# Output biases added by VectorE, half sums for the retention's means, and counts in fp32r

## What was changed

- Linear attention: the product of ones and bias is gone; VectorE adds the bias to `h`, in two halves, between its steps of the first projection.
- Mixture: the table of chosen experts, the triangular matrix and the ones are fp32r; ScalarE makes the copy of the triangular matrix.
- Retention: the product of ones and bias is gone; VectorE adds the bias to the first 12 tiles of `h` in batch 0 and to the other tiles in threes after their normalisation. VectorE sums the two channel halves of the outputs and of the squares, and TensorE multiplies each sum once. The order of VectorE's steps around it changes, and all but the first tile's gathers move from the stage ahead into the retention.

```diff
@@ linear attention
                 for k in range(KC):
-                    pe.matmul(ps[0:CHUNK, RING + t % RING, 0:D], x_s[:, t % RING, k, :], w_o[:, k, :], start=(k == 0), stop=False)
-                pe.matmul(ps[0:CHUNK, RING + t % RING, 0:D], ones[0:1, :], b_o[0:1, :], start=False, stop=True).then_inc(o_mult, 1)
+                    mm = pe.matmul(ps[0:CHUNK, RING + t % RING, 0:D], x_s[:, t % RING, k, :], w_o[:, k, :],
+                                   start=(k == 0), stop=(k == KC - 1))
+                mm.then_inc(o_mult, 1)
...
                 if n >= 1:
                     sum_q(n - 1)
+                if n < 2:
+                    half = h[:, NT // 2 * n:NT // 2 * (n + 1), :]
+                    v.tensor_tensor(half, half, b_o[:].unsqueeze(1).broadcast_to([CHUNK, NT // 2, D]), ALU.add).then_inc(bias_added, 1)
...
@@ mixture
-                pe.matmul(ps[0:CHUNK, GL, COUNT_AT:COUNT_AT + EXPERTS * GT], early[:], chosen, start=True, stop=True)
-                pe.matmul(ps[0:CHUNK, GL, SUM_AT:SUM_AT + EXPERTS * GT], ones[:], chosen, start=True, stop=True).then_inc(counted, 1)
+                pe.matmul(ps[0:CHUNK, GL, COUNT_AT:COUNT_AT + EXPERTS * GT], early_r[:], by_pair, start=True, stop=True)
+                pe.matmul(ps[0:CHUNK, GL, SUM_AT:SUM_AT + EXPERTS * GT], ones[:], by_pair, start=True, stop=True).then_inc(counted, 1)
...
@@ retention, GpSimd
-            for n in range(1, LATE_B):
-                late.gather(n)
+            late.gather(range(1, GT))
...
@@ retention, TensorE
             def means(b):
-                pe.wait_ge(o_ok, b * NCH + NCH)
+                pe.wait_ge(o_summed, b + 1)
...
-                for m in range(KC):
-                    mm = pe.matmul(ps[:, MISC, 0:S], share[:], o_t[:, b % 2, m, :], start=(m == 0), stop=(m == KC - 1))
-                mm.then_inc(mean_mult, 1)
+                pe.matmul(ps[:, MISC, 0:S], share[:], late.sums[:, 0, :], start=True, stop=True).then_inc(mean_mult, 1)
...
             def variances(b):
-                pe.wait_ge(sq_ok, b + 1)
+                pe.wait_ge(sq_summed, b + 1)
...
-                for m in range(KC):
-                    mm = pe.matmul(ps[:, MISC, 0:S], share[:], sq[:, m, :], start=(m == 0), stop=(m == KC - 1))
-                mm.then_inc(var_mult, 1)
+                pe.matmul(ps[:, MISC, 0:S], share[:], late.sums[:, 1, :], start=True, stop=True).then_inc(var_mult, 1)
...
                     for m in range(KC):
...
-                    mm = pe.matmul(ps[0:CHUNK, MISC, D * (j % 2):D * (j % 2) + D], ones[0:1, :], b_o[0:1, :], start=False, stop=True)
...
@@ retention, VectorE
+            def sum_o(b):
+                v.wait_ge(o_ok, b * NCH + NCH)
+                wait_if(v, mean_mult, b)
+                v.tensor_tensor(late.sums[:, 0, :], o_t[:, b % 2, 0, :], o_t[:, b % 2, 1, :], ALU.add).then_inc(o_summed, 1)
+
+            def sum_squares(b):
+                v.wait_ge(sq_ok, b + 1)
+                wait_if(v, var_mult, b)
+                v.tensor_tensor(late.sums[:, 1, :], sq[:, 0, :], sq[:, 1, :], ALU.add).then_inc(sq_summed, 1)
...
+            def add_bias(first, n):
+                rows = h[:, first:first + n, :]
+                v.tensor_tensor(rows, rows, b_o[:].unsqueeze(1).broadcast_to([CHUNK, n, D]), ALU.add).then_inc(bias_added, 1)
...
                 keep_state(b, 0)
+                if b >= 1:
+                    sum_o(b - 1)
                 for r in range(2, RG):
                     mask(b, 0, r)
                 if b >= 1:
                     centre(b - 1)
+                if LATE_B <= b + 2 < B:
+                    late_normal(b + 2)
+                if b in LATE_UNITS:
+                    late_moments(LATE_UNITS.index(b))
                 if b >= 2:
                     add(b - 2, 0)
                 if b >= 3:
                     stats(b - 3)
-                if b in LATE_UNITS:
-                    late_moments(LATE_UNITS.index(b))
-                if LATE_B <= b + 2 < B:
-                    late_normal(b + 2)
-                for r in range(RG):
+                for r in range(2):
+                    mask(b, 1, r)
+                if b >= 1:
+                    sum_squares(b - 1)
+                for r in range(2, RG):
                     mask(b, 1, r)
                 keep_state(b, 1)
+                if b == 0:
+                    add_bias(0, GT)
+                for n in LATE_JOINS.get(b, ()):
+                    join(n)
...
                 if b >= 1:
                     normal(b - 1)
-                for n in LATE_JOINS.get(b, ()):
-                    join(n)
+                if b == 0:
+                    join(1)
+            sum_o(B - 1)
             centre(B - 1)
...
```

More of the change, by code:

```diff
@@ L612, in linear_attention @@
         var_ready, root_done, n_ok, n_turned = sem("var_ready"), sem("root_done"), sem("n_ok"), sem("n_turned")
-        n_t_ok, o_mult, h_ok, ones_ok = sem("n_t_ok"), sem("o_mult"), sem("h_ok"), sem("ones_ok")
+        n_t_ok, o_mult, h_ok, bias_added = sem("n_t_ok"), sem("o_mult"), sem("h_ok"), sem("bias_added")
         k_inv_ok, zero_ok, zeroed = sem("k_inv_ok"), sem("zero_ok"), sem("zeroed")
@@ L616, in linear_attention @@
         zeros = sb("zeros", [128, D + 1])
-        ones = sb("ones", [1, CHUNK])
         ps = ctx.enter_context(nc.psum_tensor("la_ps", [128, 8, 512], F32))
@@ L652, in _ @@
             g.memset(zeros[:], 0.0).then_inc(zero_ok, 1)
-            g.memset(ones[:], 1.0).then_inc(ones_ok, 1)
             with g.Fori(0, NT // 2) as i:
@@ L742, in project_row @@
                 for k in range(KC):
-                    pe.matmul(ps[0:CHUNK, RING + t % RING, 0:D], x_s[:, t % RING, k, :], w_o[:, k, :], start=(k == 0), stop=False)
-                pe.matmul(ps[0:CHUNK, RING + t % RING, 0:D], ones[0:1, :], b_o[0:1, :], start=False, stop=True).then_inc(o_mult, 1)
-            pe.wait_ge(ones_ok, 1)
+                    mm = pe.matmul(ps[0:CHUNK, RING + t % RING, 0:D], x_s[:, t % RING, k, :], w_o[:, k, :],
+                                   start=(k == 0), stop=(k == KC - 1))
+                mm.then_inc(o_mult, 1)
             for t in range(2):
@@ L908, in stats_row @@
                 v.bn_stats(h_stats[:, t, :], h[:, t, :]).then_inc(stats_ok, 1)
+            v.wait_ge(bias_added, 2)
             AHEAD = 6
@@ L971, in recursive_mixture @@
                                                          given.keep)
-        ones = sb("ones", [CHUNK, CHUNK])
+        ones, early_r = sb("ones", [CHUNK, CHUNK], F32R), sb("early_r", [CHUNK, CHUNK], F32R)
+        chosen = sb("chosen", [CHUNK, GT, EXPERTS], F32R)
         lg = sb("lg", [CHUNK, GT, EXPERTS])
-        rank = sb("rank", [CHUNK, 4, GT, EXPERTS])
+        rank = sb("rank", [CHUNK, 3, GT, EXPERTS])
         cw = sb("cw", [CHUNK, GT, EXPERTS])
@@ L991, in recursive_mixture @@
         loaded, bias_loaded = given.loaded, sem("bias_loaded")
+        early_ok = sem("early_ok")
         ones_ok, dve, var_ready, root_done = sem("ones_ok"), sem("dve"), sem("var_ready"), sem("root_done")
@@ L1153, in count @@
                 pe.wait_ge(hot_ok, ex + 1)
-                chosen = rank[:, 1].rearrange("p t e -> p (t e)")
-                pe.matmul(ps[0:CHUNK, GL, COUNT_AT:COUNT_AT + EXPERTS * GT], early[:], chosen, start=True, stop=True)
-                pe.matmul(ps[0:CHUNK, GL, SUM_AT:SUM_AT + EXPERTS * GT], ones[:], chosen, start=True, stop=True).then_inc(counted, 1)
+                pe.wait_ge(early_ok, 1)
+                by_pair = chosen[:].rearrange("p t e -> p (t e)")
+                pe.matmul(ps[0:CHUNK, GL, COUNT_AT:COUNT_AT + EXPERTS * GT], early_r[:], by_pair, start=True, stop=True)
+                pe.matmul(ps[0:CHUNK, GL, SUM_AT:SUM_AT + EXPERTS * GT], ones[:], by_pair, start=True, stop=True).then_inc(counted, 1)
             def turn_x(s, q, loads):
@@ L1248, in _ @@
             nc.scalar.sqrt(small[:, 1, :], small[:, 0, :]).then_inc(root_done, 1)
+            act.wait_ge(loaded, 16 * 7)
+            nc.scalar.copy(early_r[:], early[:]).then_inc(early_ok, 1)
             def keep_rows(ex, b):
@@ L1308, in _ @@
                 v.sem_inc(s, n)
-            v.memset(ones[:], 1.0).then_inc(ones_ok, 1)
+            v.memset(ones[:].bitcast(F32), 1.0).then_inc(ones_ok, 1)
             c = Chain(v, dve)
@@ L1360, in choose @@
                 c.wait()
-                v.tensor_scalar(rank[:, 1], rank[:, 0], 2.0, None, ALU.is_lt).then_inc(hot_ok, 1)
+                v.tensor_scalar(chosen[:], rank[:, 0], 2.0, None, ALU.is_lt).then_inc(hot_ok, 1)
                 yield
-                c.step(v.tensor_scalar(rank[:, 2], rank[:, 0], 0.0, None, ALU.is_equal))
-                c.step(v.tensor_scalar(rank[:, 3], rank[:, 0], 1.0, None, ALU.is_equal))
+                c.step(v.tensor_scalar(rank[:, 1], rank[:, 0], 0.0, None, ALU.is_equal))
+                c.step(v.tensor_scalar(rank[:, 2], rank[:, 0], 1.0, None, ALU.is_equal))
                 v.wait_ge(hot_ok, ex + 1)
                 c.wait()
```

(29 more changed lines are left out.)

## The program it belongs to

```python
# layer 0, attention: linear attention, LayerNorm, output product with a bias
out = (out - mu) * jax.lax.rsqrt(var + EPS) * ln_g + ln_b
h = h + (out @ Wo.T + bo)
# layer 0, feed-forward: four rounds, top 2 of 4 experts
logits = flat @ Wg[r] + bg[r]
vals, idx = jax.lax.top_k(logits, TOPK)
...
cur = cur + out.reshape(b, s, h)
# layer 1, attention: retention
retained = jnp.einsum('bhst,bhtd->bhsd', scores * mask, V)
mu = jnp.mean(retained, axis=-1, keepdims=True)
var = jnp.var(retained, axis=-1, keepdims=True)
normed = (retained - mu) * jax.lax.rsqrt(var + LN_EPS) * gamma + beta
h = h + (normed * G @ Wo + bo)
```

## The kernel as it stood

| What | Value |
|---|---|
| time, median of 3 runs | 2517.55 us (2516.77 to 2520.48) |
| the profiled execution's own time | 2517.12 us |
| its span | 2515.3 us |
| PE busy | 2191.0 us (87%) |
| DVE busy | 1389.8 us (55%) |
| ACT busy | 875.6 us (35%) |
| POOL busy | 719.8 us (29%) |
| mean granted TensorE clock | 0.937 |

### Profiler output for the unedited kernel

One profiled execution on the slowest core, in us unless ns is written; L12 is line 12 of the kernel. 1 busy time (PEld: TensorE's weight loads), 2 busy tenths in 40 slices (PEclk: granted clock), 3 DMA queues, 4 the chain that ended last, 5 costly groups with the idle time before them and its releaser, 6 DMA issues. The chain is left out here.

```text
span 2515.3 us, 48217 instructions
## 1 busy us (share of the span) xinstructions
PE 2191.0 (87%) x14652; PEld 1822.2 (72%) x14653; DVE 1389.8 (55%) x2760; ACT 875.6 (35%) x1752; POOL 719.8 (29%) x587
## 2 busy tenths in 40 slices
PE   4058996399999999999999999999978898699898
PEld 2054754298998988989988989899865665589854
DVE  8976836156565564555554655656646655443322
ACT  1033523133333333333333333333333342353232
POOL 6001000404325423523351353245014010217232
PEclk9998955699999999999999999999989998699999
DMA  3006241212223213322231232133231000005232
GB/s 75 1 2 189 88 157 64 55 35 73 69 63 84 75 52 76 81 58 72 73 79 55 64 83 70 54 81 84 70 114 42 1 1 1 5 8 189 94 116 79
DMA packets 168706, 171.91 MB, mean 68 GB/s; under 512 B 74909, under 2 KB 151557, under 8 KB 167069
## 3 DMA queue, kind: packets, MB, share of 16 engines
q1 hardware_dynamic: 89820, 115.17, 14.7%
q0 software_dynamic: 78656, 53.66, 9.2%
HBM read 93.64 MB, written 75.65 MB: 67 GB/s over the span
## 5 line engine op out<-in xcount | busy, mean ns | idle before, releaser
L1193 PE MATMUL mo_ps<-mo_w_hi,mo_g_hi 128*128 x1536 | 464.7, 303 | 8.0 <-DVE mo_y L1470 7.9
L1462 DVE TENSOR_TENSOR mo_g_lo<-mo_ps,mo_g_hi 128x512 fp32r<-128x512 f32 x384 | 265.4, 691 | 369.2 <-ACT mo_g_hi L1272 369.2
L1102 POOL DMA_INDIRECT mx_sorted<-h,mo_place x192 | 259.3, 1351 | 634.3 <-issue 518.1
L1193 PE MATMUL mo_ps<-mo_w_lo,mo_g_hi 128*128 x1536 | 433.0, 282 | 0.0
L1193 PE MATMUL mo_ps<-mo_w_hi,mo_g_lo 128*128 x1536 | 432.7, 282 | 0.0
L1267 ACT ACTIVATE mo_g<-mo_g 128x512 f32<-128x512 f32 x384 | 242.8, 632 | 530.4 <-DVE mo_g L1457 529.7
L1457 DVE TENSOR_TENSOR mo_g<-mo_ps,mo_b 128x512 f32<-128x512 f32 x384 | 264.7, 689 | 216.3 <-PE mo_ps L1175 207.9
L1114 POOL DMA_INDIRECT mo_y_rows<-my_sorted,mo_place x168 | 230.7, 1373 | 370.6 <-issue 287.6
L1175 PE MATMUL mo_ps<-mo_w_hi,mo_x_hi 128*128 x768 | 305.7, 398 | 7.5 <-issue 6.5
L1175 PE MATMUL mo_ps<-mo_w_hi,mo_x_lo 128*128 x768 | 304.7, 397 | 0.0
L1175 PE MATMUL mo_ps<-mo_w_lo,mo_x_hi 128*128 x768 | 301.8, 393 | 3.0 <-issue 3.0
(11 more groups left out here) (400 smaller groups left out, 3387.5 us busy)
## 6 DMA issues: line engine op xcount, KB each, us to landing
mo_x<-mx_sorted SPq DMA_DIRECT2D x192, 128.0 KB, 3.3
my_sorted<-mo_y SPq DMA_DIRECT2D x192, 128.0 KB
mo_w_lo<-in_mo_w_dram SPq DMA_DIRECT2D x4, 2048.0 KB, 14.6
mx_sorted<-la_zeros SPq DMA_DIRECT2D x2, 3072.0 KB
x_sorted<-la_zeros SPq DMA_DIRECT2D x1, 4626.0 KB
ex_x<-x_sorted SPq DMA_DIRECT2D x36, 128.5 KB, 2.1
h_sorted<-la_zeros SPq DMA_DIRECT2D x1, 4608.0 KB
ex_h_rows<-h_sorted SPq DMA_DIRECT2D x36, 128.0 KB, 2.0
```

The source lines that it names most:

```text
L1102: gp.indirect_dma_start(x_sorted[grp], bass.IndirectOffsetOnAxis(ap=place[:, grp, k, t:t + 1].bitcast(U32), axis=0), row_of(grp, t), None) ...
L1193: mm = pe.matmul(ps[:, Y, 256 * s:256 * s + D], gs[:, hf, 128 * f:128 * f + 128], w2[part][:, ds(e, 1), HF * hf + f, :].rearrange("p o d - ...
L1462: v.tensor_tensor(g_lo[:, hf, :], ps[:, TURN + hf, :], g_hi[:, hf, :].bitcast(F32), ALU.subtract).then_inc(lo_ok, 1)
```

## Timing with the edit

Change in run time: -2.8%.

The changed kernel takes 2446.11 us (median of 4 runs, 2444.39 to 2449.04) against 2517.16 us before (median of 4, with one run more than the 2517.55 us above): a ratio of 0.9717 with a 95% interval of 0.970 to 0.9734, so 71 us less. The profiled execution took 2444.39 us. Of 15 executions of the kernel before that ran beside the experiments, 13 took 2510.78 to 2524.44 us and two 2482.41 and 2487.58 us; no trace of those two exists, and the medians include them.

The account below looks back on a forecast made before the run. TensorE was taken as the limit in the linear attention's last projection, at 1.2 GHz. With the clock back 51 - 5 + 9 + 1 = 56 us less, without it 28 (about 2489 us); predicted 2466 us, range 2450 to 2497.

Parts of the forecast that it names:

- this mechanism: Linear attention's last projection: without the one-row bias product the clock may come back from 0.50, remaining 57 us becoming about 29.
- its two sums: Whole kernel: 51 - 5 + 9 + 1 = 56 us less with the clock back; 28 without, about 2489 us.
- 51 less 5: Linear attention: 51 us gained in the last projection with the clock back, 5 charged for VectorE's bias adds.
- I keep 9 us: Retention: about 2.4 us less TensorE stream per batch, 19 in all, cut to 9 us for VectorE's added work.
- The half sums: Retention: VectorE gains two sums, about 0.45 us each, one ahead of the state that TensorE already waits for.
- the deduction: Retention: the cut from 19 us to 9 for VectorE's two sums and bias adds.
- VectorE's adds beside the first projection: Linear attention: two bias adds, some 4.1 us each, hold the ring of banks longer; 5 us charged.
- The moved gathers: Between mixture and retention: gathers coming late, part of the strongest way to slower, about 2525 us; slower 0.04.
- The counts: Counts in single-pass form: worth about 1 us.

## Review

### Why the prediction was right in its main cause and wrong in its sum

The main cause of the measured outcome is TensorE's clock in the linear attention's output projection: with the one-row bias product gone the granted clock came back from 0.50 (1.2 GHz) to 1.00 (2.4 GHz) some 4 us into the stage, and the stage went from 81.3 to 27.2 us. That product's depth held the clock down: with the same product made 111 rows deep, and nothing removed, the stage took 38 us and the kernel 2480.58 us. The prediction (2466 us, range 2450 to 2497, for 2446.11 measured) had this mechanism, at somewhat better than even odds, and its size, 51 us for 54.1. Its 2466 us lay between its two sums, 56 us less with the clock back and 28 without; 71 us less was measured. It missed the range by 4 us because of other terms, and these missed both ways: the linear attention was worth 33 us alone, where 51 less 5 had been forecast, and the retention 29 for a forecast 9, with some 6 more from the gathers. That the time fell so close to the range is partly luck.

- **The retention, "I keep 9 us": the step that failed.** It took 29.3 us less. The prediction counted 19 us of TensorE's stream, 2.4 us a batch for six bias records and four records of the means and variances, and took 10 off for VectorE's new work. Both were mis-sized, the stream by far the more: from its first to its last product TensorE was busy 35.2 us less (235.5 before, 200.4 after) and idle 5.9 us more (46.5 and 52.4). The bias products were most of it: put back in the changed kernel they made it 2467.15 us, 21 us more, with TensorE busy 24.4 us longer in this stage; the records that the half sums save make another 9.4. By the timeline a one-row product of two records costs 0.70 us a tile at 2.4 GHz, where two records of the deep product beside it take 0.46 (eight take 1.82), so the three tiles of a batch alone take 2.1 us, and more where the loop's end runs at 1.2 GHz.
- **VectorE's order: not in the sum.** The prediction saw VectorE's work added and not that its order changed as well, which kept the added idle time small. With the old order put back the kernel took 2457.84 us, 12 us more; the means of batches 1 and 2 waited 4.4 and 3.6 us behind the joins, and TensorE was idle 60.3 us in the stage, 7.9 more than in the changed kernel.
- **The half sums: right to distrust, not enough.** Here the deduction was due in full. With both products back and the sums gone the kernel took 2441.76 us, no more than the changed kernel; a steady batch went from 26.4 to 26.0 us. The sum sits between TensorE and a product that it needs at once, so the 0.54 us that it saves came back as a 0.90 us wait. In that batch the sum took 1.20 us; in a batch where it took 0.50 the wait was 0.20.
- **The end of the stage: not in the sum.** Of the 54 us that the output projection gained, 14 were handed back: SyncE's queue of weight loads and stores, which the shorter stage no longer covers, was issuing until 368.9 us, while VectorE was done at 354.7. The traces show the order of the two, and no run moved the loads or the stores. With the linear attention's part alone the kernel gained 33 us, not the 47 that the projection's 54 and the 7 us lost ahead of it would leave.
- **VectorE's adds beside the first projection: right, somewhat small.** 5 us were charged; the output projection starts 7.4 us later, relative to the first product. The two adds took 3.35 and 3.52 us.
- **The moved gathers: wrong way.** They appeared only as a risk. The retention starts 6.5 to 6.7 us after the last gather of the stage ahead, and with four gathers fewer there it starts 6.4 us earlier behind the mixture.
- **The counts: small, as forecast.** 1 us was forecast; the mixture took 3.5 us less in these two traces. Over all traces it took 1450.4 to 1453.4 us in the four kernels with the old counts and 1448.5 to 1450.3 in the four with the new, so some 2 to 3 us are theirs.

On the rule behind the clock, the Trainium skill's page "TensorE: Matmul & The Clock Gate", section "What's actually happening", says that the gate is set by how busy TensorE has been and that activity releases it. The changed kernel agrees, with 0.50 at the start of the stage and 1.00 some 4 us later. The kernel before does not agree with busy time as the profile counts it: TensorE was busy for all 80.00 us of the stretch and stayed at 0.50. The measurement decides: the busy column alone did not foretell the clock.

### What to carry to other kernels

A one-row product cost no less stream than a deep one here (0.70 us for two records of 256 columns, against 0.46), and in a stage that TensorE enters at the low clock it can cost the clock as well: look for stretches that are fully busy and yet granted 0.50, and ask which instruction sets them apart. A product may be halved by another engine's sum only if that sum can be made before TensorE comes to it; otherwise the wait takes the saving, as it did here. When a stage is about to shrink by half, ask what else ran under its cover, since a queue of loads and stores may now end it, as the order of the queue suggests here.

### What the runs showed of the hardware that was not expected

The half sum of the outputs, 333 elements from two halves of a tile in SBUF, took 498 to 1198 ns, while the like sum of the squares took 489 to 497. VectorE and GpSimd in one batch of the changed kernel:

```profile
1956.22 1.59 POOL L1676 TENSOR_TENSOR re_zg<-re_z,re_g_t 128x666 f32<-128x666 f32 x1 [21.04 <-ACT re_z L1925]
1956.99 1.20 DVE L2009 TENSOR_TENSOR ex_w_gu<-re_o_t 128x333 f32<-128x333 f32 x1
```

All six long ones (0.97 to 1.20 us) started while this product of GpSimd, of two SBUF tiles, was under way and ended 0.4 us after it (here 1958.19 and 1957.81); the two of 0.50 us met none. The Trainium skill's page "SBUF — State Buffer", section "Who interferes with whom", says that a VectorE instruction with two inputs in SBUF contends with a GpSimd instruction that reads SBUF; the rows agree, with 1.20 us in place of 0.50. No run here took GpSimd's product away, so that this is the cause is argued from the overlap alone.
